# Four residual layers on one core: the low-rank adapters of layers 0 and 1 laid out anew

**Trace summary.** One profiled execution on the slowest core, in us unless ns is written; L12 is line 12 of the kernel. 1 busy time (PEld: TensorE's weight loads), 2 busy tenths in 40 slices (PEclk: granted clock), 3 DMA queues, 4 the chain that ended last, 5 costly groups with the idle time before them and its releaser, 6 DMA issues. The chain is left out here.

```text
span 2508.6 us, 37682 instructions
## 1 busy us (share of the span) xinstructions
PE 2418.4 (96%) x11826; PEld 2051.1 (82%) x11827; DVE 928.6 (37%) x1450; ACT 463.2 (18%) x583; POOL 550.4 (22%) x483
## 2 busy tenths in 40 slices
PE   8968999999999999999979999999999989999999
PEld 6857888888888888888868888888888868888888
DVE  4335333333233333333221121212111147777776
ACT  3113122112222222122121111111111111111111
POOL 2001111111011111111034050415000034444443
PEclk9988999999999999999989999999999989999999
DMA  4243333223333333333334353344333356566564
GB/s 172 92 147 101 82 86 79 72 49 76 81 85 80 81 83 83 81 85 80 101 104 152 100 164 95 126 134 134 92 94 98 84 177 216 210 208 218 202 219 164
DMA packets 246167, 300.21 MB, mean 120 GB/s; under 512 B 152563, under 2 KB 175476, under 8 KB 246132
## 3 DMA queue, kind: packets, MB, share of 16 engines
q1 hardware_dynamic: 86980, 176.80, 22.4%
q10 hardware_dynamic: 154032, 105.93, 15.4%
q0 software_dynamic: 5120, 17.04, 2.0%
HBM read 191.14 MB, written 108.56 MB: 119 GB/s over the span
## 5 line engine op out<-in xcount | busy, mean ns | idle before, releaser
L1357 PE MATMUL p_x<-w_hi,x_hi 128*128 x1040 | 405.9, 390 | 13.5 <-DVE x_lo L1310 13.5
L1358 PE MATMUL p_x<-w_lo,x_hi 128*128 x1040 | 405.6, 390 | 0.0
L1359 PE MATMUL p_x<-w_hi,x_lo 128*128 x1040 | 405.5, 390 | 0.0
L1052 PE MATMUL p_out<-x_hi,m_hi 128*128 128x512 f32 x1024 | 403.9, 394 | 0.0
L1053 PE MATMUL p_out<-x_lo,m_hi 128*128 128x512 f32 x1024 | 399.6, 390 | 0.0
L1054 PE MATMUL p_out<-x_hi,m_lo 128*128 128x512 f32 x1024 | 399.5, 390 | 0.0
L1357 PEld LDWEIGHTS p_x<-w_hi,x_hi 128*128 128x128 f32 x1040 | 195.9, 188 | 54.6 <-issue 13.9
L1358 PEld LDWEIGHTS p_x<-w_lo,x_hi 128*128 128x128 f32 x1040 | 195.9, 188 | 40.8
L1359 PEld LDWEIGHTS p_x<-w_hi,x_lo 128*128 128x128 f32 x1040 | 195.8, 188 | 40.9
L1533 PE MATMUL p_y<-t_hi,u_hi 128*128 128x512 f32 (+3 forms) x768 | 226.5, 349 | 0.5 <-DVE u_lo L1476 0.5
L1054 PEld LDWEIGHTS p_out<-x_hi,m_lo 128*128 128x128 f32 x1024 | 192.8, 188 | 40.6
(11 more groups left out here) (268 smaller groups left out, 3054.2 us busy)
## 6 DMA issues: line engine op xcount, KB each, us to landing
x_dram<-x_out ACTq DMA_DIRECT2D x258, 256.0 KB, 3.1
x_raw<-x_dram SPq DMA_DIRECT2D x132, 256.0 KB, 2.8
x_raw<-xt_dram SPq DMA_DIRECT2D x64, 512.0 KB, 6.2
x_raw<-x_dram SPq DMA_DIRECT2D x64, 512.0 KB, 4.8
t_raw<-kpad_dram SPq DMA_DIRECT2D x64, 512.0 KB, 5.7
out_dram<-out_sb ACTq DMA_DIRECT2D x64, 512.0 KB, 5.0
w_raw<-w2t_dram POOLq DMA_DIRECT2D x32, 512.0 KB, 3.9
pa_raw<-pa_dram SPq DMA_DIRECT2D x124, 72.0 KB, 2.0
```

The costliest lines, as they stand in the source:

```text
L1052: pe.matmul(out, w_hi, v_hi, start=start, stop=False)
L1357: pe.matmul(out, x_hi[:, k, :], hi, start=(k == 0), stop=False)
L1358: pe.matmul(out, x_hi[:, k, :], lo, start=False, stop=False)
L1359: last = pe.matmul(out, x_lo[:, k, :], hi, start=False, stop=(k == KB - 1))
```

**Old kernel.**

- median of three runs: 2503.58 us
- span of the profiled execution: 2508.6 us
- mean granted TensorE clock: 0.984 of full speed
- TensorE busy (matmul): 2418.4 us, 96%
- VectorE, ScalarE, GpSimd busy: 928.6, 463.2, 550.4 us
- layers 0 and 1: first and last product of `p_out`: 208.1 and 1285.3 us
- products of 512 columns in them: 3840
- pairs of 400 and 200 columns: 512

**Task.**

```python
# layer 0: W plus eight rank-16 experts, two of them gated per token
base = einsum('btd,od->bto', x, W)
gates = top-2 softmax of (x Wr^T + 5 * one_hot(language of the batch))
x = x + base + 2 * einsum('bter,bte,eor->bto', einsum('btd,erd->bter', x, A), gates, B)
# layer 1: W, b plus one of 32 rank-16 adapters, picked per batch
x = x + x W^T + b + 2 * (x lora_As[adapter]) lora_Bs[adapter]
# layer 2: one of eight 1024x1024 matrices, picked per batch
x = x + x weight[expert]^T
# layer 3: a long convolution over the width, with a kernel made from state-space parameters,
#          then a mask by the batch's length
x = x + mask * (conv(x, K) + D x)
```

**Modification.**

- `by_token` is laid out as pair 0 (32 columns), the 136 fixed columns, pair 1 (32 columns). A group reads a window of 168 columns that starts at 0 for even groups and at 32 for odd ones: its products have 336 and 168 columns in place of 400 and 200. The 336 are two strips of 168 in memory.
- `take_tokens` writes a group's adapter ranks twice, to the upper and the lower half of `ranks1_by_token` (64 elements as before), and `last_ranks` is done by halves of 256 tokens, with `ba_tile` that holds four batches' columns twice.
- The adapter's b matrix, `b_both`, has for each half of the tile the four batches' high parts on 64 partitions and their low parts on the other 64. A block's products with it are then, for each half of the tokens, one by h1_hi and one by h1_lo: four of 256 columns in place of three of 512 (low by low is now included).
- GpSimd makes b's high parts in two instructions of 64 partitions each; the low parts go to VectorE (`b_lo`, two instructions behind `ranks1`), which writes them on the other 64 partitions.
- The first block's rank products, and with them the waits for h1 and b, come after the 24 products over x of block 1.
- ScalarE does all of `x_hi` ahead of the take of block 0. SyncE loads x ahead of `pa`.
- `own2` has one element for a batch, read with a step of zero; it is made of two masks. `split_pa` has six instructions for a half in place of four.

```diff
-TW = FW + TB // 2 * RANK
+PW = 2 * RANK
+TW = FW + 2 * PW
+WIN = FW + PW
+HALF_TOK = TOK // 2
...
-        ba_hi, ba_lo = both(nc, "ba_tile", [P, TB * RANK], ctx)
+        ba_hi, ba_lo = both(nc, "ba_tile", [P, 2, P], ctx)
-        b_hi, b_lo = both(nc, "b1_tile", [P, D], ctx)
+        b_both = sb("b1_tile", [P, 2, D], F32R)
...
                 def ahead(t, par):
                     slots = adapters_of(t)
+                    load_x(t, par)
                     load_pa(t, slots)
-                    load_x(t, par)
                     load_b(t, slots)
...
-                        pool.tensor_scalar(hi, raw[:, :, 0:KB, :], 1.0, 0.0, ALU.mult, ALU.add
-                                           ).then_inc(pa_hi_ready, 1)
-                        pool.tensor_scalar(last_hi, raw[:, :, KB, :], 1.0, 0.0, ALU.mult, ALU.add
-                                           ).then_inc(pa_hi_ready, 1)
-                        pool.wait_ge(pa_hi_ready, t * 4 + (2 * half + 2))
-                        pool.tensor_tensor(lo, raw[:, :, 0:KB, :], hi, ALU.subtract).then_inc(pa_ready, 1)
-                        pool.tensor_tensor(last_lo, raw[:, :, KB, :], last_hi, ALU.subtract).then_inc(pa_ready, 1)
+                        for n in range(2):
+                            pool.tensor_scalar(pairs[n][0], of_pair[n], 1.0, 0.0, ALU.mult, ALU.add
+                                               ).then_inc(pa_hi_ready, 1)
+                        pool.tensor_scalar(last_hi, last_raw, 1.0, 0.0, ALU.mult, ALU.add).then_inc(pa_hi_ready, 1)
+                        pool.wait_ge(pa_hi_ready, t * 6 + (3 * half + 3))
+                        for n in range(2):
+                            pool.tensor_tensor(pairs[n][1], of_pair[n], pairs[n][0], ALU.subtract).then_inc(pa_ready, 1)
+                        pool.tensor_tensor(last_lo, last_raw, last_hi, ALU.subtract).then_inc(pa_ready, 1)
...
-                    pool.tensor_scalar(b_hi[:], w_raw[:], 1.0, 0.0, ALU.mult, ALU.add).then_inc(b_hi_ready, 1)
-                    pool.wait_ge(b_hi_ready, t + 1)
-                    pool.tensor_tensor(b_lo[:], w_raw[:], b_hi[:], ALU.subtract).then_inc(b_ready, 1)
+                    for half in range(2):
+                        rows = slice(half * P // 2, (half + 1) * P // 2)
+                        pool.tensor_scalar(b_both[rows, half, :], w_raw[rows, :], 1.0, 0.0, ALU.mult, ALU.add
+                                           ).then_inc(b_hi_ready, 1)
+                        pool.wait_ge(b_hi_ready, t * 2 + half + 1)
+                        pool.sem_inc(pool_passed, 1)
...
-                        if ahead and o < 2:
-                            x_hi(t + 1, 1 - par, range(o * XC // 2, (o + 1) * XC // 2))
+                        if ahead and o == 0:
+                            x_hi(t + 1, 1 - par, range(XC))
...
+                def b_lo(t):
+
+                    for half in range(2):
+                        rows = slice(half * P // 2, (half + 1) * P // 2)
+                        others = slice((1 - half) * P // 2, (2 - half) * P // 2)
+                        dve.wait_ge(b_hi_ready, t * 2 + half + 1)
+                        dve.tensor_tensor(b_both[others, half, :], w_raw[rows, :], b_both[rows, half, :], ALU.subtract
+                                          ).then_inc(b_ready, 1)
...
                     ranks1(t)
+                    b_lo(t)
                     k_angles(t)
...
-                        both_parts = by_token[:, s * 2 // SUB].rearrange("p k h c -> p k (h c)")
+                        window = by_token[:, s * 2 // SUB, :, :, s % 2 * PW:s % 2 * PW + WIN]
...
-                                return pe.matmul(p_tok[s % 2][:, 0:2 * TW], x_hi[:, k, tokens], both_parts[:, k, :],
+                                return pe.matmul(p_tok[s % 2][:, 0:2 * WIN], x_hi[:, k, tokens], window[:, k],
...
-                            pe.matmul(p_tok[s % 2][:, 0:TW], x_lo[:, k, tokens], both_parts[:, k, 0:TW],
+                            pe.matmul(p_tok[s % 2][:, 0:WIN], x_lo[:, k, tokens], window[:, k, 0],
...
-                    three(p_h1[:], ba_hi[:], ba_lo[:], g_parts[par][0][:], g_parts[par][1][:],
-                          stop=True).then_inc(ranks_done, 1)
+                    for half in range(2):
+                        tokens = slice(half * HALF_TOK, (half + 1) * HALF_TOK)
+                        last = three(p_h1[:, tokens], ba_hi[:, half, :], ba_lo[:, half, :],
+                                     g_parts[par][0][:, tokens], g_parts[par][1][:, tokens], stop=(half == 1))
+                    last.then_inc(ranks_done, 1)
+
+                def add_ranks(t, par, o):
+
+                    cols = slice(o * P, (o + 1) * P)
+                    three(p_out[o % 4][:], m_hi[:, KB, cols], m_lo[:, KB, cols], g_parts[par][0][:], g_parts[par][1][:])
+                    if o == 0:
+                        pe.wait_ge(h1_ready, t + 1)
+                        pe.wait_ge(b_ready, t * 2 + 4)
+                    for half in range(2):
+                        tokens = slice(half * HALF_TOK, (half + 1) * HALF_TOK)
+                        for part in (h1_hi, h1_lo):
+                            last = pe.matmul(p_out[o % 4][:, tokens], b_both[:, half, cols], part[:, tokens],
+                                             start=False, stop=(half == 1 and part is h1_lo))
+                    last.then_inc(out_done, 1)
...
-                        three(out, m_hi[:, KB, cols], m_lo[:, KB, cols], g_parts[par][0][:], g_parts[par][1][:])
-                        if o == 0:
-                            pe.wait_ge(h1_ready, t + 1)
-                            pe.wait_ge(b_ready, t + 2)
-                        three(out, b_hi[:, cols], b_lo[:, cols], h1_hi[:], h1_lo[:], stop=True
-                              ).then_inc(out_done, 1)
+                        if o == 1:
+                            add_ranks(t, par, 0)
+                        if o > 0:
+                            add_ranks(t, par, o)
```

More of the change, by code:

```diff
@@ L286, in _ @@
                                    compare_op=ALU.is_ge, fill=0.0))
[L287 to L294, removed]
+                for first, own in ((0, own_low), (P // 2, keep["own2"])):
+                    step(pool.memset(own[:], 2.0))
+                    halves = own[:].rearrange("p (a b) -> p a b", a=2)
+                    step(pool.affine_select(out=halves, in_=halves, pattern=[[0, 2], [-RANK, TB // 2]], base=-first,
+                                            channel_multiplier=1, compare_op=ALU.is_ge, fill=0.0))
+                    step(pool.affine_select(out=halves, in_=halves, pattern=[[0, 2], [RANK, TB // 2]],
+                                            base=RANK + first, channel_multiplier=-1, compare_op=ALU.is_gt, fill=0.0))
+                pool.tensor_tensor(keep["own2"][:], keep["own2"][:], own_low[:], ALU.add).then_inc(consts_ready, 1)
                 with pool.Fori(1, 4) as i:
@@ L602, in layers01_phase @@
         ranks1_by_token = sb("ranks1_by_token", [P, SUB, P])
-        with_lo = sb("with_lo", [P, TW])
+        with_lo = sb("with_lo", [P, WIN])
         x2_out = sb("x2_out", [P, 2, TOK])
@@ L695, in load_pa @@
                     for half in range(2):
-                        sp.wait_ge(pa_ready, t * 4 + (2 * half + 2))
+                        sp.wait_ge(pa_ready, t * 6 + (3 * half + 3))
                         for b in range(TB // 2):
@@ L718, in _ @@
                 for half in range(2):
-                    sp.dma_start(by_token_raw[:, half, :, 1, 0:FW], io["fixed"]).then_inc(fixed_loaded, 16)
+                    sp.dma_start(by_token_raw[:, half, :, 1, PW:PW + FW], io["fixed"]).then_inc(fixed_loaded, 16)
                 slots = adapters_of(0)
@@ L765, in split_pa @@
                         raw = (first_pa_raw[half] if first else pa_raw[:]).rearrange("p b (k r) -> p b k r", r=RANK)
[L766 to L769, removed]
+                        pairs = [[by_token[:, half, :, part, cols:cols + PW].rearrange("p k (b r) -> p b k r", r=RANK)
+                                  for part in range(2)] for cols in (0, PW + FW)]
@@ L770, in split_pa @@
+                        of_pair = [raw[:, 2 * n:2 * n + 2, 0:KB, :] for n in range(2)]
+                        last_hi, last_lo = [part[:, half, :].rearrange("p (a b r) -> p a b r", a=2, r=RANK)
                                             for part in (ba_hi, ba_lo)]
+                        last_raw = raw[:, None, :, KB, :].to_broadcast([P, 2, TB // 2, RANK])
                         pool.sem_inc(pool_passed, 1)
-                        pool.tensor_scalar(hi, raw[:, :, 0:KB, :], 1.0, 0.0, ALU.mult, ALU.add
-                                           ).then_inc(pa_hi_ready, 1)
@@ L889, in take_tokens @@
                         bank = p_tok[s % 2]
-                        half = s * 2 // SUB
-                        dve.tensor_tensor(ranks0[:, s, :], bank[:, 0:FW], with_lo[:, 0:FW], ALU.add
```

(9 more changed lines are left out.)

24 lines of the change are left out of this document (13 added, 11 removed).

**Predicted.** TensorE, busy 96% of the span, was taken as the bound, so shorter products and a removed wait shorten the program: 27.4 + 14.0 - 0.3 + 22.6 = 63.7 us off the 2503.6 median, said as 2440, range 2431 to 2457.

**After the run.** New time over old: 0.9783, so faster.

| | before | changed |
|---|---|---|
| median, same session (4 runs each) | 2504.39 us (2502.79 to 2509.16) | 2451.33 us (2446.95 to 2452.3) |
| span of the profiled execution | 2508.6 us | 2450.3 us |
| mean granted TensorE clock | 0.984 | 0.986 |
| from the mask of tile 1 to that of tile 15 | 953.81 us, 68.13 a tile | 897.84 us, 64.13 a tile |

The ratio is 0.9783 [0.9769, 0.9797]. On a second chip, with four runs of the changed kernel and eight of the one before, it is 0.9771 [0.9754, 0.9787]. The forecast was 2440 us, with tiles of 63.95 us.

The account below looks back on a forecast made before the run.

Parts of the forecast that it names:

- The 5.0 us for the median: Last step of the sum: the median lies 5.0 us below the profiled span, so 2503.6 less 63.7 gives 2439.9.
- Products of b: TensorE's blocks: four products of 256 columns for three of 512 save 0.214 us a block, 27.4 us in all.
- the last ranks: TensorE's `last_ranks`: six products of 256 columns in place of three of 512, 16 times, cost 0.3 us.
- First products: TensorE's 336 and 168 columns for 400 and 200: 0.027 us saved a pair, 32 pairs in 16 tiles, 14.0 us.
- The wait for x_lo: TensorE's wait in 14 tiles goes once x is loaded at the tile's start: 22.6 us saved, slack 3.7.
- What is late next, pa: pa's load and GpSimd's split, now behind x: half 1 ready 2.2 us before it is wanted, the thinnest margin.
- rival (c): First products: a wait stays as VectorE and GpSimd hamper each other, about 1.5 us a tile, 2462 us; chance 0.13.
- Rival (d): Chain of x and pa's splits on one queue and buffer, decisive at 6.4 us longer; 2527 at 8 us; chance 0.04.
- Waits moved and work hidden: Moved orders, h1 and b (cover 5 us), masks and rank writes on VectorE, GpSimd and ScalarE: hidden, taken as nothing.
- The start: Start of layers 0 and 1, the one 19.7 us wait for pa's half 0: taken as 0, 1 us either way.

Follow-up runs that it names:

- e3: The changed kernel with b's products, last ranks, mask, rank writes and b's low parts as before (not stacked): 2475.32 us, ratio 0.9871.
- e8: The changed kernel with SyncE holding pa's loads until block 0 of the running tile is done: 2535.79 us, ratio 1.0114.
- e5: The changed kernel with block 0's rank products at the end of block 0 again: 2451.8 us, ratio 0.9781.
- e9: The changed kernel with block 0's rank products and ScalarE's x_hi both in their old order: 2451.66 us, ratio 0.9776.

**Why the prediction was right, and where it missed.**

The changed kernel came in at 2451.33, inside 2431 to 2457, and faster as forecast, but 11.3 us above 2440. The 11.3 us are made up of three: 63.7 forecast less 2508.6 - 2450.3 = 58.3 won by spans, 5.4; the 5.0 subtracted for the median; and 1.0 between the changed kernel's own span and its median (rounded). Of the 5.4, 3.1 are b's products and 2.8 the start; 1.2 came back in layers 2 and 3, which took that much less in this execution; and the 0.7 left is about the 0.86 us that the sum credits to tile 0's own first products, which stand ahead of the first block, where the 2.8 is counted already.

- **The 5.0 us for the median** was the wrong step of its working, not of the chip. The three runs shown had a median of 2503.58; the other medians of before are 2504.39, 2508.36, 2507.58 and 2508.8, and the execution profiled took 2509.16. From the span alone, 2444.9, the error is 6.4.
- **Products of b**, 27.4 less 0.3 for the last ranks: the mis-sized term. Measured by leaving it out it is 24.0 (25.3 by medians). The profile shows where most of it went: four of 256 at 0.12 take 0.48, not 0.467, so 0.20 a block, 25.7 in all; six in `last_ranks` at 0.12 take 0.72 against 0.68, 0.6 us in all. That makes 25.1. The price had come from three products in layer 3 with starts printed to 0.01 us. The last 1.1 us lies within the blocks too: from one block's first product with b to the next one's the changed kernel takes 845.89 - 839.27 = 6.62 us and e3 takes 861.08 - 854.28 = 6.80, 0.18 less and not 0.20. What stretches the rest of the block by so little stays open.
- **First products**, 14.0: 12.8 and 12.9 from two sides in the tiles, 11.3 and 11.5 by medians. The price of a pair was right: it came out at 0.266 where 0.267 was forecast, from the reading with a floor under the short product. The count was not: the sum takes 16 sets, but one of them is made ahead of tile 0, and the term for the start uses up what that same set saves. From its first product to the end of its last copy it took 193.41 + 0.33 - 182.31 = 11.43 us before and 194.89 + 0.30 - 183.93 = 11.26 in the changed kernel's profiled execution, 0.2 less and not 0.86. The medians' last 1.4 us are within what the start moves between executions.
- **The wait for x_lo**, 22.6: 21.8 alone. Pricing it by the one tile nearly free of it, rather than by the 16.1 us shown, was right. x arrived as forecast (last chunk at +9.2 us of the tile, forecast +10), and TensorE no longer waits in the tiles.
- **What is late next, pa**: right in kind, too wide in size. Half 1's slack is 1.0 us, not 2.2. GpSimd stood 4.3 us between the two halves, where 3.7 was forecast, and half 0's split took 5.0 us, not 3.1, for it runs beside x_lo on VectorE; half 0 landed about 1 us sooner than forecast, at +10.65. This is the hampering of rival (c), which cost GpSimd 1.9 us and VectorE 0.2 (below): it halved the margin and did not use it up.
- **Rival (d)**: right in kind, but it decides sooner than the prediction wrote, which was at 6.4 us longer than reckoned. Pushed to 26.7 us into the tile, 4.9 later than the 21.85 reckoned, half 1 made the kernel slower than before, 2535.79 (e8). The price is 5.7 us a tile for waits of 3.2; by the waits alone it would have been 69.4 - 20.7 = 48.7 us and 2500, still faster than before. The step that missed there is a wait priced at its length.
- **Waits moved and work hidden**, taken as nothing: shown for the two orders, which e5 and e9 undo at no cost. The cover of 5 us for h1 and b was not needed: without the moved ranks 0.3 us is left.
- **The start**, 0 with 1 either way: the first product of `p_out` came 2.8 us later in the profiled execution (210.9) and 0.7 in the second (208.8); in the two of before it stood at 208.1 and 210.7. The scatter between executions is as large as the difference, so what the change itself does there isn't shown.

The Trainium skill, SBUF — State Buffer, "Who interferes with whom", says that a VectorE instruction with two SBUF operands and a GpSimd one that reads SBUF shut each other out for a whole instruction. The trace agrees: two high parts took 2.80 us beside x_lo and 0.78 alone. The four x_lo beside them took 4.83 us. In e8, where GpSimd is idle beside them, they took 4.62:

```profile
853.19 4.62 DVE L887 TENSOR_TENSOR x_lo<-x_raw,x_hi 128x1024 fp32r<-128x1024 f32 x4
```

So there GpSimd paid nearly all and VectorE 0.2 us. `h_lo`, beside GpSimd's second high part, took 1.47 us where half an x_lo, my estimate for it alone, is 0.62, so there VectorE paid.

**What to carry to other kernels.**

Where an engine is busy without a gap, a shorter instruction is worth its distance of starts, read from like sizes elsewhere in the trace; that held within 3% for a pair and 12% for b's products, whose price came from three neighbouring starts. Count apart what runs ahead of the loop. Two changes that look independent share a margin: the order of loads was worth 22 us alone and 69 with stacked b, so test an order again after each change that alters what runs beside its chain. A wait that is not hidden can cost more than its length: waits of 2.8 and 3.2 us in the mean cost 4.8 and 5.7 us a tile here, some 1.7 times. Compare a forecast with the span of the execution it was read from.

**What the runs showed of the hardware that wasn't expected.**

- Behind waits of 2.77 and 3.22 us TensorE's clock was at 0.50 for the next 4 us and at 0.75 in the mean of 4 more, which cost about 3 us. What a wait cost beyond itself went by steps: 0.25 to 0.5 us where the clock held, 1.8 to 1.9 or 2.9 to 3.4 where it fell. Its length alone does not say which. In the kernel before, a wait of 1.88 us was followed by the lower clock and one of 1.91 was not (first the two products behind the waits, then the windows):

```profile
505.26 0.44 PE L1070 MATMUL p_tok<-by_token,x_hi 128*128 128x400 f32 x1 [1.88 <-DVE x_lo L876]
...
914.01 0.44 PE L1070 MATMUL p_tok<-by_token,x_hi 128*128 128x400 f32 x1 [1.91 <-DVE x_lo L876]
```

```profile
506.00:510.00 4.00, 4.00 (x18) 3.98 (x18) 0.32 (x2) 0.33 (x1) 0.00 (x0) 0.57 0.74 167
915.00:919.00 4.00, 4.00 (x30) 4.00 (x28) 0.43 (x2) 0.33 (x1) 0.00 (x0) 1.00 0.70 155
```

- A product of 256 columns and the short one of a pair, of 168, cost nearly the same: 0.12 us in the rows above, and by estimate 0.115, which is 0.266 for the pair less the prediction's 0.151 for the 336.
- On GpSimd the same two instructions took 0.78 us alone, 1.74 beside `b_lo` and 2.80 beside x_lo, while VectorE's own there changed little (`b_lo` 2.56 against 2.47, four x_lo 4.83 against 4.62).
